# Source rows of the adjacency and item transfers at multiples of 256 bytes

## The chip, the cores and the metric

The kernel runs on the 8 cores of one Trainium2 chip. Each core computes 1,250 of the 10,000 rows of the result; the cores don't exchange anything. The metric is the device time in microseconds (us) of the slowest core.

## The reference

All arrays are fp32. What is computed, cut to what matters:

```python
h = jnp.maximum(_layernorm(x, axis=-1), 0.0)        # x: 10000 x 128
items = item_feat @ W_item.T + b_item               # 10000 x 128
users = h @ W_user.T + b_user                       # 10000 x 128
out = x + jax.nn.relu(adj @ items + users)          # adj: 10000 x 10000
```

The product of the adjacency matrix with `items` is nearly all of the work, and the adjacency matrix nearly all of the memory traffic: 50 MB for each core.

## The kernel before

**Layout.** Each core holds its share transposed: users (1,250 columns) along the free dimension, the items along the partitions, 78 tiles of 128 items and a tail of 16. The 1,250 users are cut into three PSUM banks of 416, 418 and 416 columns (`WIDTHS`), where the result accumulates over all tiles.

**Precision.** TensorE multiplies in fp32r. To keep fp32 accuracy each operand is split in a high and a low part: the high part is a copy rounded to fp32r (ScalarE), the low part the difference (VectorE). Each tile and bank gets three products: high weights with high adjacency, low weights with high adjacency, high weights with low adjacency.

**Pieces.** The adjacency matrix comes in pieces (`PIECES`), one DMA each, into a ring of six slots (`a_ring`, `A_SLOTS`, `SLOT` words each). There are 50 of them: 29 pairs of tiles (128 partitions x 2,500 words), 14 single tiles (1,250 words; the first pair and the last six pairs are cut in two) and, for the last six tiles, 7 end pieces by bank (1,248, 1,254, 832 and 416 words). ScalarE makes the high part into `high_ring` (four slots, `high_piece`, L291), VectorE the low part into `low_ring` (three slots, `low_piece`, L365), TensorE multiplies (L449). A slot of `a_ring` is free when VectorE is done with it (`low_done`), and only then SP issues the transfer of the piece six places on (`load_piece`, L261).

**Items.** The weights of the main product, `items`, are computed on the way in 13 groups of six tiles: their features come by DMA (`load_items`, L247, 768 words for each partition) into a ring of four slots, TensorE multiplies them by `W_item` (L442), VectorE adds the bias (L350), and both split the sum (L284, L357). The first group comes with `first_cols`.

**Order.** It is written out by hand: each engine runs over the pieces, and tables (`LOAD_BEFORE`, `H_BEFORE`, `BIAS_AFTER`, `H_AFTER`) say beside which piece a group of items is loaded, multiplied and split. All transfers are issued by SP on one queue: `first_cols`, `x_rows`, `later_cols`, then the pieces with the item groups between them (twelve groups, one ahead of about every third pair), and last the three stores of the result. The users' part (layer norm, transposes, product with `W_user`) is done by the 14th piece. At the end VectorE applies relu and adds x (`finish_bank`, L374), bank by bank.

**Sources in memory.** `adj_pairs` holds the pairs one behind the other, 128 rows of 2,500 words each (10,000 bytes); a single tile is the left or the right half of these rows. `adj_end` holds the last six tiles in 128 rows of 7,500 words (30,000 bytes), ordered by bank; an end piece is a range of columns. `item_cols` is one array of 128 rows of 9,984 words (39,936 bytes); a group is a range of 768 columns.

Of the kernel before, what the change touches and what calls it, by code (L numbers as in the profile page):

```python
# [19 lines left out]
P = 128  # L20
HID = 128
# [3 lines left out]
USERS = N_USER // CORES  # L25
TILES = N_ITEM // P
TAIL = N_ITEM - TILES * P
WIDTHS = (416, 418, 416)
BANKS = len(WIDTHS)
BANK_AT = [sum(WIDTHS[:b]) for b in range(BANKS)]  # L30
END_TILES = 6
PAIRS = (TILES - END_TILES) // 2
SINGLES = (0, *range(PAIRS - 6, PAIRS))

END_CUTS = ((3, 3), (3, 3), (3, 2, 1))
SLOT = max(2 * USERS, END_TILES * max(WIDTHS))

Piece = namedtuple("Piece", "tiles banks")
PIECES = []
# [10 lines left out]
N_PIECES = len(PIECES)  # L50
# [4 lines left out]
GROUP_SIZES = (END_TILES,) * (TILES // END_TILES)  # L55
GROUPS = len(GROUP_SIZES)
GROUP_TILE = [sum(GROUP_SIZES[:g]) for g in range(GROUPS)]
GROUP_PIECE = [next(i for i, piece in enumerate(PIECES) if t in piece.tiles) for t in GROUP_TILE]
GROUP_OF = [g for g, size in enumerate(GROUP_SIZES) for _ in range(size)]
GROUP_COLS = END_TILES * HID  # L60
LOAD_LEAD, H_LEAD, BIAS_LEAD, SPLIT_LEAD = 10, 10, 8, 5
ITEM_SLOTS, SUM_SLOTS, H_SLOTS = 4, 2, 3
# [47 lines left out]
def piece_width(piece):  # L110

    return sum(WIDTHS[b] for b in piece.banks)


def piece_cols(piece):
    return len(piece.tiles) * piece_width(piece)


def product_cols(piece, tile, b):

    at = (tile - piece.tiles[0]) * piece_width(piece) + BANK_AT[b] - BANK_AT[piece.banks[0]]
    return at, at + WIDTHS[b]
# [3 lines left out]
FIRST_COLS = {"w_item": HID, "b_item": HID, "items": GROUP_SIZES[0] * P}  # L126
# [6 lines left out]
    return [tensor[:, end - w:end] for end, w in zip(ends, widths.values())]  # L133


def build(nc, adj_pairs, adj_end, adj_tail, x_rows, item_cols, first_cols, later_cols, out):
    ctx = ExitStack()
    with ctx:
        def sb(name, shape, dt=F32):
            return ctx.enter_context(nc.sbuf_tensor(name, shape, dt))  # L140

        def sem(name):
            return ctx.enter_context(nc.semaphore(name))


        a_ring = sb("a_ring", [P, A_SLOTS * SLOT])
        high_ring = sb("high_ring", [P, HIGH_SLOTS * SLOT], F32R)
        low_ring = sb("low_ring", [P, LOW_SLOTS * SLOT], F32R)

# [4 lines left out]
        first = sb("first", [P, sum(FIRST_COLS.values())])  # L154
# [28 lines left out]
        item_in = [sem(f"item_in{s}") for s in range(ITEM_SLOTS)]  # L183
# [37 lines left out]
        def ring(tensor, slots, i):  # L221

            at = i % slots * SLOT
            return tensor[:, at:at + piece_cols(PIECES[i])]

        def group(tensor, slots, g):

            at = g % slots * GROUP_COLS
            return tensor[:, at:at + GROUP_SIZES[g] * HID]
# [11 lines left out]
        @block.sync  # L241
        def _(sp):
            def load_items(g):
                if g > ITEM_SLOTS:
                    sp.wait_ge(h_multiplied, g - ITEM_SLOTS + 1)
                at = GROUP_TILE[g] * P
                sp.dma_start(group(item_ring, ITEM_SLOTS, g),  # L247
                             item_cols[:, at:at + GROUP_SIZES[g] * P]).then_inc(item_in[g % ITEM_SLOTS], 16)

            def load_piece(i):  # L250
                if i >= A_SLOTS:
                    sp.wait_ge(low_done, i - A_SLOTS + 1)
                piece = PIECES[i]
                if len(piece.banks) == BANKS:
                    pair, half = divmod(piece.tiles[0], 2)
                    source = adj_pairs[pair * P:(pair + 1) * P, half * USERS:half * USERS + piece_cols(piece)]
                else:
                    at = END_TILES * BANK_AT[piece.banks[0]]
                    at += (piece.tiles[0] - (TILES - END_TILES)) * piece_width(piece)
                    source = adj_end[:, at:at + piece_cols(piece)]  # L260
                sp.dma_start(ring(a_ring, A_SLOTS, i), source).then_inc(a_in[i % A_SLOTS], 16)  # L261

            sp.dma_start(first[:, :], first_cols).then_inc(first_in, 16)  # L263
            sp.dma_start(xr[:, :], x_rows).then_inc(x_in, 16)  # L264
            sp.dma_start(later[:, :], later_cols).then_inc(later_in, 16)  # L265
            for i in range(N_PIECES):
                for g in range(1, GROUPS):
                    if LOAD_BEFORE[g] == i:
                        load_items(g)
                load_piece(i)  # L270
                if i == TAIL_LOAD:
                    sp.dma_start(tail_raw[:, :], adj_tail).then_inc(tail_in, 16)
            for b in range(BANKS):
                sp.wait_ge(bank_finished, b + 1)
                cols = slice(BANK_AT[b], BANK_AT[b] + WIDTHS[b])
                sp.dma_start(out[:, cols], xo[:, cols]).then_inc(out_stored, 16)
            sp.wait_ge(out_stored, BANKS * 16)
# [151 lines left out]
        def _(pe):  # L429
# [15 lines left out]
            def product(i, tile, weights, moving, b, start=False, stop=False):  # L445
                g = GROUP_OF[tile]
                at = g % H_SLOTS * GROUP_COLS + (tile - GROUP_TILE[g]) * HID
                lo, hi = product_cols(PIECES[i], tile, b)
                return nc.tensor.matmul(sums[b][:, 0:WIDTHS[b]], weights[:, at:at + HID], moving[:, lo:hi],  # L449
                                        start=start, stop=stop)  # L450
# [123 lines left out]
```

## Time and profile before

| | us |
|---|---|
| median of 3 runs | 186.16 |
| lowest and highest of the runs | 186.11, 187.12 |
| profiled execution, span of the slowest cores (2 and 4) | 187.7 |
| profiled execution, span of the fastest core (1) | 184.3 |

| busy, core 2 | us | share of the span |
|---|---|---|
| PE, matmuls | 172.7 | 92% |
| PEld, weight loads (beside PE) | 157.1 | 84% |
| DVE (VectorE) | 138.6 | 74% |
| ACT (ScalarE) | 113.2 | 60% |
| DMA queue, share of 16 engines | | 93% |

The profiled execution's own time is known by its cores' spans, the longest of which is 187.7 us. The span goes from the first to the last instruction. PE is a matmul unit that is pipelined: a busy PE is not PE at its peak. The chain of waits follows the work that ended last back from the last instruction, at each step to what released it; "DMA" in it is the time from a transfer's issue to its landing, with the time that it stood in the queue. The windows give the busy time of each engine in a stretch, the granted TensorE clock (1.00 is full), the mean busy share of the 16 DMA engines, and what they moved.

### The profile page before, as it was taken

How to read it: one execution, taken by the hardware profiler on the slowest of the kernel's cores; microseconds unless marked ns; L12 is line 12 of the kernel's file. 1: busy time of each engine (PE TensorE's matmuls, PEld its weight loads, DVE VectorE, ACT ScalarE, POOL GpSimd, SP SyncE). 2: the span in 40 equal slices, each digit the busy share in tenths (PEclk: the TensorE clock that was granted, in tenths of full speed). 3: DMA queues.
4: the chain of work that ended last, by engine and by line, in shares of the span. 5: the costliest groups of instructions: out<-in, count | busy, mean ns of one | idle time of the engine just before them, and what ended most of it. 6: DMA issues, size and time to landing. Idle time of an engine off the chain costs nothing.

```text
span 187.7 us, 2261 instructions; the slowest of 8 cores (184.3 to 187.7 us)
## 1 busy us (share of the span) xinstructions
PE 171.1 (91%) x896; PEld 155.9 (83%) x896; DVE 138.6 (74%) x107; ACT 113.3 (60%) x86; POOL 0.2 (0%) x4
## 2 busy tenths in 40 slices
PE   5649799999999999999999999979999999999993
PEld 4538687898997999978889878858979799999982
DVE  2286099669879778577597786769685699978883
ACT  3073479797793874656564464465545883866650
POOL 0000000000000000000000000000000000000000
PEclk9996999999999999999999999999999999999999
DMA  6999999999999999999999999999999868999932
GB/s 168 216 290 336 330 307 334 326 314 339 330 316 333 325 332 312 329 349 315 328 336 328 331 323 336 328 335 318 347 309 320 332 186 244 280 323 342 343 148 91
DMA packets 9833, 56.94 MB, mean 303 GB/s; under 512 B 1104, under 2 KB 1616, under 8 KB 6112
## 3 DMA queue, kind: packets, MB, share of 16 engines
q1 hardware_dynamic: 9824, 56.81, 92.8%
q8 instruction: 7, 0.11, 0.2%
q14 instruction: 2, 0.02, 0.1%
HBM read 56.16 MB, written 0.64 MB: 303 GB/s over the span
## 4 chain that ended last, share of the span: by engine, by line
DMA 69%; DVE 13%; ACT 7%; SPq 3%; issue 3%; PE 2%; DVEq 0%
DMA a_ring<-adj_pairs 65%; DVE low_ring L365 11%; ACT high_ring L291 7%; DMA a_ring<-adj_end 5%; PE sums L449 2%; SPq L261 2%; DVE h_sum L350 1%; SPq L247 1%; DVE h_low L357 1%; DVE xo L374 0%; SPq L265 0%; SPq L264 0%; SPq L263 0%; DVEq L364 0%; DVEq L348 0%
## 5 line engine op out<-in xcount | busy, mean ns | idle before, releaser
L365 DVE TENSOR_TENSOR low_ring<-a_ring,high_ring 128x2500 fp32r<-128x2500 f32 (+5 forms) x50 | 108.9, 2188 | 38.1 <-ACT high_ring L291 37.8
L291 ACT ACTIVATE high_ring<-a_ring 128x2500 fp32r<-128x2500 f32 (+5 forms) x50 | 91.1, 1834 | 56.5 <-DMA a_ring<-adj_pairs 52.5
L449 PE MATMUL sums<-high_ring,h_high 128*128 128x416 f32 (+1 forms) x234 | 55.4, 364 | 7.0 <-ACT high_ring L291 6.9
L449 PE MATMUL sums<-low_ring,h_high 128*128 128x416 f32 (+1 forms) x234 | 55.6, 367 | 2.7 <-DVE low_ring L365 2.7
L449 PE MATMUL sums<-high_ring,h_low 128*128 128x416 f32 (+1 forms) x234 | 53.2, 355 | 0.0
L449 PEld LDWEIGHTS sums<-high_ring,h_high 128*128 128x128 f32 x234 | 42.6, 191 | 11.5 <-issue 10.7
L449 PEld LDWEIGHTS sums<-low_ring,h_high 128*128 128x128 f32 x234 | 42.6, 191 | 10.9 <-DVE low_ring L365 10.2
L449 PEld LDWEIGHTS sums<-high_ring,h_low 128*128 128x128 f32 x234 | 44.6, 191 | 0.6
L442 PE MATMUL h_ps<-first,item_ring 128*128 128x128 f32 x144 | 17.8, 275 | 0.0
L442 PEld LDWEIGHTS h_ps<-first,item_ring 128*128 128x128 f32 x144 | 17.8, 191 | 0.1
L357 DVE TENSOR_TENSOR h_low<-h_sum,h_high 128x768 fp32r<-128x768 f32 x13 | 12.4, 952 | 0.9 <-ACT h_high L284 0.9
L284 ACT ACTIVATE h_high<-h_sum 128x768 fp32r<-128x768 f32 x13 | 10.9, 840 | 2.5 <-DVE h_sum L350 2.5
L350 DVE TENSOR_TENSOR h_sum<-h_ps,first 128x768 f32<-128x768 f32 x13 | 12.3, 950 | 0.0
L386 DVE BATCH_NORM_STATS2 stats<-xr 128x6 f32<-128x128 f32 x10 | 2.1, 278 | 6.1 <-DMA xr<-x_rows 6.1
L300 ACT ACTIVATE xo<-sums 128x512 f32<-128x512 f32 (+1 forms) x3 | 1.4, 527 | 7.9 <-PE sums L479 7.9
L442 PEld LDWEIGHTS h_ps<-first 128*128 128x128 f32 x12 | 2.6, 329 | 2.3 <-DMA first<-first_cols 2.3
L442 PE MATMUL h_ps<-first 128*128 128x128 f32 x12 | 2.9, 434 | 1.7 <-DMA first<-first_cols 1.7
L339 ACT ACTIVATE xr<-xr,shift,rstd 128x128 f32<-128x128 f32 x10 | 4.1, 481 | 0.0
L485 PE MATMUL aux<-tail_moving 128*128 128x416 f32 x7 | 2.8, 572 | 1.4 <-DVE tail_moving L380 1.4
L485 PEld LDWEIGHTS aux<-tail_moving 128*128 128x128 f32 x7 | 2.2, 326 | 1.5 <-DVE tail_moving L380 1.4
L316 ACT ACTIVATE tail_moving<-tail_raw 16x1250 fp32r<-16x1250 f32 x2 | 2.5, 1236 | 0.0
L518 PE MATMUL sums<-user_t,later 128*128 128x416 f32 (+1 forms) x6 | 2.3, 513 | 0.0
(29 smaller groups left out, 19.8 us busy)
## 6 DMA issues: line engine op xcount, KB each, us to landing
a_ring<-adj_pairs SPq DMA_DIRECT2D x29, 1250.0 KB, 21.3
a_ring<-adj_pairs SPq DMA_DIRECT2D x14, 625.0 KB, 8.7
item_ring<-item_cols SPq DMA_DIRECT2D x12, 384.0 KB, 21.8
a_ring<-adj_end SPq DMA_DIRECT2D x3, 624.0 KB, 9.0
a_ring<-adj_end SPq DMA_DIRECT2D x2, 627.0 KB, 8.6
xr<-x_rows SPq DMA_DIRECT2D x1, 640.0 KB, 7.1
first<-first_cols SPq DMA_DIRECT2D x1, 512.0 KB, 5.1
a_ring<-adj_end SPq DMA_DIRECT2D x1, 416.0 KB, 8.7
```

Source lines behind the costliest of these rows:

```text
L261: sp.dma_start(ring(a_ring, A_SLOTS, i), source).then_inc(a_in[i % A_SLOTS], 16)
L284: nc.scalar.activation(group(h_high, H_SLOTS, g), group(h_sum, SUM_SLOTS, g), ACT.Copy).then_inc(h_high_done, 1)
L291: nc.scalar.activation(ring(high_ring, HIGH_SLOTS, i), ring(a_ring, A_SLOTS, i), ACT.Copy).then_inc(high_done, 1)
L316: nc.scalar.activation(tail_moving[p:p + TAIL, :], tail_raw[:, :], ACT.Copy).then_inc(tail_high_done, 1)
L339: last = nc.scalar.activation(rows, rows, ACT.Relu, bias=shift[:, g:g + 1], scale=rstd[:, g:g + 1])
L350: nc.vector.tensor_tensor(group(h_sum, SUM_SLOTS, g).rearrange("p (t h) -> p t h", t=n), h_ps[g % 2][:, 0:n * HID].rearrange("p (t h) -> p ...
L357: nc.vector.tensor_tensor(group(h_low, H_SLOTS, g), group(h_sum, SUM_SLOTS, g), group(h_high, H_SLOTS, g).bitcast(F32), ALU.subtract).then ...
L365: nc.vector.tensor_tensor(ring(low_ring, LOW_SLOTS, i), ring(a_ring, A_SLOTS, i), ring(high_ring, HIGH_SLOTS, i).bitcast(F32), ALU.subtrac ...
L442: last = nc.tensor.matmul(h_ps[g % 2][:, cols], items[:, cols], w_item, start=True, stop=True)
L449: return nc.tensor.matmul(sums[b][:, 0:WIDTHS[b]], weights[:, at:at + HID], moving[:, lo:hi], start=start, stop=stop)
L485: nc.tensor.matmul(aux[:, 0:WIDTHS[0]], tail_moving[:, 0:P], tail_moving[:, 0:WIDTHS[0]], start=True, stop=True)
L518: nc.tensor.matmul(sums[b][:, 0:WIDTHS[b]], w_user, user_t[:, BANK_AT[b]:BANK_AT[b] + WIDTHS[b]], start=False, stop=False)
```

## The change

Three things change; all of them concern where data lies.

- `adj_pairs` and `adj_end` are replaced by one array, `adj_pieces`, in which each of the 50 pieces has a block of its own: 128 rows, one behind the other, each padded with zeros to a multiple of 64 words (256 bytes). The pitch of a pair's rows becomes 2,560 words (10,240 bytes), that of a single tile 1,280 (5,120 bytes), of the end pieces 1,280, 832 (as they are) and 448. The transfers read as many words as before and leave the padding out.
- `item_cols` is replaced by `item_groups`, where each group is a block of 128 rows of 768 words (3,072 bytes, a multiple of 256).
- `SLOT`, the size of a slot of the three rings on the chip, is rounded up from 2,508 words to 2,512 (10,048 bytes, a multiple of 64).

`adj_tail`, `x_rows`, `first_cols` and `later_cols` stay as they are. The instructions of all engines, their shapes, their order and their waits stay the same.

```diff
-SLOT = max(2 * USERS, END_TILES * max(WIDTHS))
+SLOT = -(-max(2 * USERS, END_TILES * max(WIDTHS)) // 16) * 16

+def pitch(cols):
+    return -(-cols // 64) * 64
+
+
+PIECE_AT = [sum(P * pitch(piece_cols(piece)) for piece in PIECES[:i]) for i in range(N_PIECES + 1)]
...
             def load_items(g):
                 if g > ITEM_SLOTS:
                     sp.wait_ge(h_multiplied, g - ITEM_SLOTS + 1)
-                at = GROUP_TILE[g] * P
                 sp.dma_start(group(item_ring, ITEM_SLOTS, g),
-                             item_cols[:, at:at + GROUP_SIZES[g] * P]).then_inc(item_in[g % ITEM_SLOTS], 16)
+                             item_groups[g * P:(g + 1) * P, :]).then_inc(item_in[g % ITEM_SLOTS], 16)
 
             def load_piece(i):
                 if i >= A_SLOTS:
                     sp.wait_ge(low_done, i - A_SLOTS + 1)
-                piece = PIECES[i]
-                if len(piece.banks) == BANKS:
-                    pair, half = divmod(piece.tiles[0], 2)
-                    source = adj_pairs[pair * P:(pair + 1) * P, half * USERS:half * USERS + piece_cols(piece)]
-                else:
-                    at = END_TILES * BANK_AT[piece.banks[0]]
-                    at += (piece.tiles[0] - (TILES - END_TILES)) * piece_width(piece)
-                    source = adj_end[:, at:at + piece_cols(piece)]
+                cols = piece_cols(PIECES[i])
+                source = adj_pieces[PIECE_AT[i]:PIECE_AT[i + 1]].rearrange("(p c) -> p c", p=P)[:, 0:cols]
                 sp.dma_start(ring(a_ring, A_SLOTS, i), source).then_inc(a_in[i % A_SLOTS], 16)
...
+    groups = item.T[:, :whole].reshape(HID, GROUPS, GROUP_COLS).transpose(1, 0, 2)
+    shared = {"item_groups": groups.reshape(GROUPS * HID, GROUP_COLS), "first_cols": np.concatenate([first[k] for k in FIRST_COLS], axis=1),
...
+        tiles = adj_t[:whole].reshape(TILES, P, USERS)
+        pieces = np.zeros(PIECE_AT[-1], f)
+        for i, piece in enumerate(PIECES):
+            lo = BANK_AT[piece.banks[0]]
+            part = tiles[list(piece.tiles), :, lo:lo + piece_width(piece)].transpose(1, 0, 2).reshape(P, -1)
+            pieces[PIECE_AT[i]:PIECE_AT[i + 1]].reshape(P, -1)[:, :part.shape[1]] = part
```

## Rows read from the trace of the kernel before

**Rows 1.** The list of cores, and parts 1 to 3 of core 2's page.
```profile
core 1: 184.3 us, clock 0.991
core 2: 187.7 us, clock 0.991
...
PE   5659898999999999999999889999999999999993
...
DMA  6999999999999999999999999999999879999922
GB/s 202 208 300 329 341 305 327 329 327 326 327 318 335 332 331 325 316 344 324 321 334 315 332 340 323 321 341 322 341 322 315 314 178 252 304 325 338 349 111 91
...
HBM read 56.16 MB, written 0.64 MB: 303 GB/s over the span
```

**Rows 2.** The chain of waits, core 2: start us, us, what (the last part).
```profile
43.57 20.36 DMA a_ring<-adj_pairs
...
63.95 2.31 ACT high_ring L291
...
66.28 2.77 DVE low_ring L365
...
122.83 22.00 DMA a_ring<-adj_pairs
...
149.96 0.04 issue
150.00 4.86 PE sums L449 x24
154.87 1.34 PE h_ps L442 x12
156.20 20.83 PE sums L449 x108
...
178.51 6.14 PE sums L449 x30
```

**Rows 3.** Windows, core 2: length; PE, PEld, DVE, ACT, POOL busy; clock, DMA share, GB/s.
```profile
20.00:150.00 130.00, 124.02 (x665) 112.11 (x664) 99.11 (x52) 85.52 (x58) 0.00 (x0) 1.00 0.99 327
45.00:60.00 15.00, 14.82 (x78) 13.04 (x76) 12.59 (x7) 10.66 (x9) 0.00 (x0) 1.00 0.98 323
120.00:135.00 15.00, 14.50 (x78) 13.11 (x77) 11.40 (x6) 7.63 (x5) 0.00 (x0) 1.00 1.00 335
150.00:160.00 10.00, 9.99 (x57) 9.86 (x58) 10.00 (x9) 6.82 (x6) 0.00 (x0) 1.00 0.84 215
165.00:175.00 10.00, 10.00 (x53) 9.61 (x53) 7.75 (x7) 6.25 (x5) 0.00 (x0) 1.00 0.98 335
```

**Rows 4.** SP's waits; lines L247, L261, L291, L365: ns min/median/max, first and last start.
```profile
SPq L261 <- DVE low_ring L365: 145.0, 44, 7.3
...
L247 SPq DMA_DIRECT2D item_ring<-item_cols x12: 452/634/711, 3.4 to 132.8; - x12
...
L261 SPq DMA_DIRECT2D a_ring<-adj_pairs x43: 327/328/739, 2.1 to 160.8; - x43
...
L291 ACT ACTIVATE high_ring<-a_ring x50: 540/2291/2304, 12.6 to 180.9; 128x2500 fp32r<-128x2500 f32 x29, 128x1250 fp32r<-128x1250 f32 x14, 128x1248 fp32r<-128x1248 f32 x3, 128x1254 fp32r<-128x1254 f32 x2
...
L365 DVE TENSOR_TENSOR low_ring<-a_ring,high_ring x50: 583/2761/2766, 14.3 to 182.6; 128x2500 fp32r<-128x2500 f32 x29, 128x1250 fp32r<-128x1250 f32 x14, 128x1248 fp32r<-128x1248 f32 x3, 128x1254 fp32r<-128x1254 f32 x2
```

**Rows 5.** The DMA queue from 120 to 135 us, and from 165 to 175 us, core 2.
```profile
q1 hardware_dynamic: 674, 5.01, 99.1%
...
item_ring<-item_cols SPq DMA_DIRECT2D x1, 384.0 KB, 16.6
...
DMA packets 753, 3.35 MB, mean 335 GB/s; under 512 B 85, under 2 KB 85, under 8 KB 752
...
q1 hardware_dynamic: 752, 3.34, 97.7%
```

More of the change, by code:

```diff
@@ L133, in columns, with build @@
     return [tensor[:, end - w:end] for end, w in zip(ends, widths.values())]
-def build(nc, adj_pairs, adj_end, adj_tail, x_rows, item_cols, first_cols, later_cols, out):
+def build(nc, adj_pieces, adj_tail, x_rows, item_groups, first_cols, later_cols, out):
     ctx = ExitStack()
@@ L535 @@
         x, adj, L0_gnn_item_feat, L0_gnn_W_item, L0_gnn_b_item, L0_gnn_W_user, L0_gnn_b_user))
-    whole, paired = TILES * P, PAIRS * 2 * P
+    whole = TILES * P
     item_tail = np.zeros((HID, P), f)
@@ L547 @@
     later = {"w_user": wu.T, "identity": np.eye(P, dtype=f), "item_tail": item_tail, "b_tail": b_tail, "mask": mask}
-    shared = {"item_cols": item.T[:, :whole], "first_cols": np.concatenate([first[k] for k in FIRST_COLS], axis=1),
+    groups = item.T[:, :whole].reshape(HID, GROUPS, GROUP_COLS).transpose(1, 0, 2)
+    shared = {"item_groups": groups.reshape(GROUPS * HID, GROUP_COLS), "first_cols": np.concatenate([first[k] for k in FIRST_COLS], axis=1),
               "later_cols": np.concatenate([later[k] for k in LATER_COLS], axis=1)}
@@ L554 @@
         adj_t = adj[c * USERS:(c + 1) * USERS].T
-        end = adj_t[paired:whole].reshape(END_TILES, P, USERS).transpose(1, 0, 2)
+        tiles = adj_t[:whole].reshape(TILES, P, USERS)
[4 more added lines that the diff above has]
+            pieces[PIECE_AT[i]:PIECE_AT[i + 1]].reshape(P, -1)[:, :part.shape[1]] = part
         rows = np.zeros((XPAD, HID), f)
@@ L558 @@
         own = {
-            "adj_pairs": adj_t[:paired].reshape(PAIRS, 2, P, USERS).transpose(0, 2, 1, 3).reshape(PAIRS * P, 2 * USERS),
-            "adj_end": np.concatenate([end[:, :, at:at + w].reshape(P, END_TILES * w)
-                                       for at, w in zip(BANK_AT, WIDTHS)], axis=1),
+            "adj_pieces": pieces,
             "adj_tail": adj_t[whole:],
@@ L567 @@
     nc = bacc.Bacc("TRN2", target_bir_lowering=False, num_devices=CORES)
-    names = ("adj_pairs", "adj_end", "adj_tail", "x_rows", "item_cols", "first_cols", "later_cols")
+    names = ("adj_pieces", "adj_tail", "x_rows", "item_groups", "first_cols", "later_cols")
     args = [nc.dram_tensor(k, in_maps[0][k].shape, F32, kind="ExternalInput").ap() for k in names]
```

## The prediction

> **What bounds the kernel now.** I read the list of cores first, then the page of core 2, its chain of waits, the windows by stage, and last the DMA queue in two stretches. Times are of core 2, one of the two slowest at 187.7 us; the fastest, core 1, ends at 184.3 us [rows 1].
>
> The page shows two resources near their limit: DMA at 9 tenths in nearly every slice from the third on, moving 315 to 344 GB/s in most, and PE at 9 tenths in most slices [rows 1]. The chain of waits tells which of them sets the end, and when. From 43.57 to 149.96 us it is four times the same figure, of which the rows show the first and the last: a pair transfer of 20.36 to 22.00 us (issue to landing), then ScalarE's split of 2.31 us, then VectorE's subtraction of 2.77 us, which frees the slot for the next transfer. From 150.00 us on it is PE alone, 4.86, 1.34, 20.83 and at last 6.14 us, up to the last addition [rows 2]. So there is a **DMA stage** up to about 150 us and a **PE stage** of some 35 us behind it.
>
> Is the 20 to 22 us latency or rate? Up to six transfers are in flight, and the DMA engines are 99% busy from 20 to 150 us, at 327 GB/s [rows 3]. The transfers stand in a queue, so it is rate. PE confirms this: its busy time in that window is 124.02 us, 5.98 us less than the window. From 150 to 160 us it falls short by 0.01 us and from 165 to 175 us by nothing, while DMA drops to 215 GB/s in the first of these, because slots come free too late for it [rows 3].
>
> A faster DMA stage therefore brings forward the start of the PE stage one for one, until PE's 5.98 us are used up. What the transfers gain behind 150 us is worth nothing: PE doesn't wait for them.
>
> **What the change does, part by part.**
>
> *Instructions.* Every engine executes the same instructions in the same order; SP's issues only name other sources. The issue of an adjacency transfer takes 328 ns, that of an item group 634 ns in the median, and SP waits 145.0 us for VectorE's subtractions in all [rows 4]. An issue that took twice as long would be hidden by that wait: 0. At the start, a difference of 0.3 us on the two early item issues, the first of them at 3.4 us, would show only if the queue ran dry; ACT's first split starts at 12.6 us [rows 4]. I take 0.
>
> *The slot size*, from 2508 to 2512 words (10,032 to 10,048 bytes, now a multiple of 64). Of before, every second slot begins 16 bytes off a multiple of 32 relative to the ring's start. ScalarE's splits have a median of 2291 and a maximum of 2304 ns, VectorE's subtractions 2761 and 2766 ns over all slots [rows 4]: no engine distinguishes between slots. 0. The write side of the transfers can't be told apart by slot in these rows; it goes into the term for the rate.
>
> *The starts of the adjacency rows.* A pair row is 10,000 bytes at a pitch of 10,000, so that its start lies 16p modulo 256 for partition p: on average 120 bytes behind a multiple of 256. After, the pitch is 10,240 and this remainder is 0. The bytes that are wanted stay the same. Upper bound of the gain: if the whole DMA stage ran at the best 15 us window. It moved 327 GB/s in the mean, and 335 in the best window, from 120 to 135 us [rows 3]; 335 / 327 is 2.5%, of 130 us 3.2 us, which PE's 5.98 us can follow. Bound on the other side: the slowest of these windows, 45 to 60 us with 323 GB/s [rows 3], would cost 1.2%, 1.6 us. Between these the nearest row is one that has the supposed fault in a stronger form. From 165 to 175 us nearly all rows are 5,000, 4,992 or 5,016 bytes long (half rows of a pair, and the end pieces with their pitch of 30,000), and start as far off as the pair rows; the bytes ahead of the start would be 120 in 5,000 instead of 120 in 10,000, 1.2% more per useful byte. Measured there: 3.34 MB in 97.7% of 16 engines x 10 us = 156.3 us, 21.4 bytes per ns of an engine. In the window from 120 to 135 us, mostly of pair rows: 5.01 MB in 99.1% of 16 x 15 us = 237.8 us, 21.1 [rows 5]. The rows with twice the offset per byte move 1.4% faster, not 1.2% slower. I take 0 for the alignment.
>
> The Trainium skill, page "DMA: Bandwidth & Descriptors", section "How a descriptor splits into AXI transactions", says against this that a transfer that starts off a multiple of 256 bytes fetches from the multiple below, and that the unused bytes cost beats: an estimate by it is 120 / 10,000 = 1.2% of the DMA stage. The comparison of the two stretches [rows 5] does not bear it out, though it doesn't exclude it, since the item groups are in the one stretch and not in the other.
>
> *The item groups.* These rows (3,072 bytes) already start at multiples of 256, with a pitch of 39,936 = 156 x 256 bytes. Only their distance changes: a group becomes one contiguous block. There are 12 of these transfers beside the first [rows 4], 12 x 128 x 3,072 bytes = 4.7 of the 56.16 MB [rows 1]. If the whole difference between 327 GB/s (with item groups) and 335 (without, 165 to 175 us) [rows 3] were due to their distance, it would be the same 3.2 us. But a stretch with items also has shorter rows, and 335 is reached from 120 to 135 us too, with an item transfer issued in it [rows 3, 5]. I take a tenth: 0.3 us. A loss is excluded here: a contiguous block is what the pair transfers already read.
>
> *Sum.* 0 + 0 + 0 - 0.3 = -0.3 us on the profiled 187.7, so 187.4. The profiled execution is 1.5 us above the median of the runs, 186.16; the same difference there gives 185.9.
>
> **Rivals.**
>
> *The offset rows cost reads (faster).* If the bytes ahead of each row were really read at the memory, and this limits the rate, the DMA stage of 130 us gains 1.2%, 1.6 us, and the item blocks up to as much again, until the bound of 3.2 us. Time: 184.6, and 183.0 at the bound. For it: all 16 engines are full and PE waits 5.98 us for them. Against it: the two stretches of [rows 5].
>
> *Aligned rows collide (slower).* Before, the 16 engines read rows of a solid block, whose starts take all sixteen multiples of 16 bytes below 256. After, every row of a pair starts at a multiple of 2,048 bytes (10,240 = 5 x 2,048), those of singles and many end pieces at one of 1,024 (5,120 = 5 x 1,024). If the memory serves neighbouring addresses by different parts, engines that start rows together now meet at the same part more often. A row for a crowded memory is the slice at 23.5 to 28.2 us: DMA at 9 tenths, but 305 GB/s [rows 1] instead of 327, 6.7% less. Over the whole DMA stage this would be 130 x 0.072 = 9.4 us; a fifth of it is 1.9 us and gives 188.0. The case decides from a loss of rate of 0.7% (0.93 us) on. Against it: a pair row takes an engine 10,000 / 21.1 = 474 ns in the mean, and each engine goes on to its next row when it is done, so that they need not start rows together; and the opening loads, whose pitches of 4,096 and 5,120 bytes would have this fault, are mixed with others too soon to tell.
>
> The same page of the Trainium skill, section "Latency and other measured facts", reports for very large row pitches (512 KiB and up) that a power of two loses rate and that 192 bytes of padding don't restore it, and offers a few KiB of padding or a contiguous layout. By it neither 10,000 nor 10,240 would be at fault, and the padding would bring nothing; no run here shows such pitches.
>
> *The change doesn't do what it says.* Where the source tensors begin isn't in the trace. If adj_pieces didn't begin at a multiple of 256 bytes, all rows would have one common offset. The time would stay at 186.2; this lies inside the forecast.
>
> **How the numbers follow.** No measurable difference, centre 185.9: 0.50. Faster by the read side, 184.6: 0.30. Slower by collisions, 188.0 or more: 0.20. About 0.5% (0.93 us, 185.2 to 187.1) is what a measurement of this kernel can tell from no change. The range goes from 183.3 to 188.0: below lies only the gain at its full bound, above only a collision of more than a fifth of its bound, together no more than 2 in 10.
>
> **What would show it.** Right: from 20 to 150 us some 327 GB/s as before, the pair transfers of the chain at 20 to 22 us, PE short of the window by some 6 us, the PE stage beginning at 149 to 151 us. The alignment rival: 331 GB/s and more in this window, and PE short by 4.5 us or less. The collisions: full share at under 324 GB/s, bytes per ns of an engine below 21. If only the windows with item groups get faster, it is their layout. If DMA is faster but the end stands still, the split into two stages is wrong.

## The result, and the profile after

| | us |
|---|---|
| before, median of 4 runs | 186.55 (186.11 to 187.12) |
| after, median of 4 runs | 184.48 (184.21 to 185.88) |
| ratio after / before | 0.989, 95% interval 0.985 to 0.992 |

The changed kernel is 1.1% faster, some 2.1 us. The forecast had been no measurable change, 185.9 us, within a range of 183.3 to 188.0; the time lies in the range, but beside the first rival's 184.6.

Before two traces are compared, a reading that the prediction got wrong. It took the 187.7 us of the profiled span for a time 1.5 us above the median. But the metric is longer than the slowest core's span: for the profiled execution of the changed kernel it is 185.88 us at a span of 183.9 us. The profile of before thus shows an execution of about 189.7 us (187.7 and the same 2.0 us, an estimate), 3 us above the median of before. In the experiments below the kernel before took 189.5 us on one chip and 186.7 to 187.1 on three others: chips differ by more than the effect. So what the first profile and the one after say of each other has to be confirmed between runs of one chip.

The list of cores, changed kernel:

```profile
core 4: 183.1 us, clock 0.990
...
core 6: 183.9 us, clock 0.988
```

The page of core 6, parts 1 and 2: PE's row and DMA's rows in 40 slices.

```profile
PE 167.2 (91%) x896; PEld 156.8 (85%) x896; DVE 138.4 (75%) x107; ACT 113.2 (62%) x86; POOL 0.2 (0%) x4
...
DMA  4899999999999999999999999999999969999922
GB/s 148 206 327 314 335 341 328 343 344 324 347 314 324 367 336 324 339 335 328 346 332 326 334 341 344 343 336 334 332 331 327 314 195 302 313 310 337 391 79 93
```

The chain of waits of core 6 (start us, us, what), answering to [rows 2]:

```profile
56.65 22.07 DMA a_ring<-adj_pieces
...
87.41 21.80 DMA a_ring<-adj_pieces
...
114.34 19.76 DMA a_ring<-adj_pieces
...
139.22 0.04 issue
139.27 1.41 PE sums L449 x6
140.68 1.34 PE h_ps L442 x12
142.01 10.25 PE sums L449 x54
152.27 1.34 PE h_ps L442 x12
153.60 27.37 PE sums L449 x144
```

The windows (length; PE, PEld, DVE, ACT, POOL busy; clock, DMA share, GB/s), core 6 and then the first of them on core 4, answering to [rows 3]:

```profile
20.00:150.00 130.00, 123.71 (x680) 115.45 (x680) 101.78 (x54) 87.70 (x61) 0.00 (x0) 1.00 0.99 331
150.00:160.00 10.00, 10.00 (x59) 9.92 (x59) 9.90 (x9) 6.77 (x6) 0.00 (x0) 1.00 0.94 292
```

```profile
20.00:150.00 130.00, 126.03 (x688) 116.75 (x687) 103.21 (x56) 89.06 (x62) 0.00 (x0) 1.00 1.00 333
```

The shape is the forecast's: transfers of 20 to 22 us one behind the other, then PE alone to the end. The same 130 us window holds 680 and 688 matmuls, where core 2 of before had 665, at 331 and 333 GB/s instead of 327 [rows 3]. That points to the DMA stage; how much of the difference is the chip's can't be read from these two profiles; by the table behind the experiments it is about half.

Two things are not as forecast. On core 6 PE stands alone from 139.22 us on, not from 149 to 151 us, and yet the end comes only 3.8 us sooner than on core 2 of before: where the last link from DMA to PE lies is no measure of the gain. And the two stages had been read from core 2 alone. On core 4 of before, just as slow with 187.7 us, the chain goes on through a transfer that lands only at 181.13 us, and leaves PE its last 2.50 us:

```profile
172.48 8.65 DMA a_ring<-adj_end
...
182.20 2.50 PE sums L449 x12
```

So what transfers gain behind 150 us is not worth nothing on every core; no run here prices it.

### The profile page after: what moved, and what is told of

Its sections match the earlier page's. It is cut to its first block, busy times and chain, and to the rows that moved or that the text cites. A ratio compares the mean times of both kernels' runs of the same rounds, so it can differ in the third digit from the quotient of the medians.

```text
span 183.9 us, 2261 instructions; the slowest of 8 cores (179.7 to 183.9 us)
## 1 busy us (share of the span) xinstructions
PE 167.2 (91%) x896; PEld 156.8 (85%) x896; DVE 138.4 (75%) x107; ACT 113.2 (62%) x86; POOL 0.2 (0%) x4
## 4 chain that ended last, share of the span: by engine, by line
DMA 56%; PE 23%; DVE 8%; ACT 6%; SPq 3%; issue 2%; DVEq 0%
DMA a_ring<-adj_pieces 56%; PE sums L449 21%; DVE low_ring L365 8%; ACT high_ring L291 6%; SPq L261 1%; PE h_ps L442 1%; SPq L253 1%; DVE h_sum L350 1%; DVE xo L374 0%; SPq L265 0%; SPq L264 0%; SPq L263 0%; DVEq L364 0%
## 5 line engine op out<-in xcount | busy, mean ns | idle before, releaser
L365 DVE TENSOR_TENSOR low_ring<-a_ring,high_ring 128x2500 fp32r<-128x2500 f32 (+5 forms) x50 | 108.8, 2187 | 33.5 <-ACT high_ring L291 33.0
L291 ACT ACTIVATE high_ring<-a_ring 128x2500 fp32r<-128x2500 f32 (+5 forms) x50 | 91.4, 1834 | 50.8 <-DMA a_ring<-adj_pieces 50.5
L449 PE MATMUL sums<-low_ring,h_high 128*128 128x416 f32 (+1 forms) x234 | 54.4, 362 | 2.1 <-DVE low_ring L365 1.9
L449 PEld LDWEIGHTS sums<-high_ring,h_high 128*128 128x128 f32 x234 | 43.1, 191 | 10.0 <-issue 9.4
L449 PEld LDWEIGHTS sums<-low_ring,h_high 128*128 128x128 f32 x234 | 43.3, 191 | 7.2 <-DVE low_ring L365 6.7
L479 PE MATMUL sums<-later,xr 128*128 128x128 f32 x10 | 1.3, 275 | 1.7 <-DMA later<-later_cols 1.7
L479 PEld LDWEIGHTS sums<-later,xr 128*128 128x128 f32 x10 | 1.1, 140 | 1.9 <-issue 1.9
```

The source lines that it names most:

```text
L291: nc.scalar.activation(ring(high_ring, HIGH_SLOTS, i), ring(a_ring, A_SLOTS, i), ACT.Copy).then_inc(high_done, 1)
L365: nc.vector.tensor_tensor(ring(low_ring, LOW_SLOTS, i), ring(a_ring, A_SLOTS, i), ring(high_ring, HIGH_SLOTS, i).bitcast(F32), ALU.subtrac ...
L479: last = nc.tensor.transpose(to[:, k * P:(k + 1) * P], xr[:, g * HID:(g + 1) * HID], ident)
```

## The experiments

Each ratio is to the kernel before, measured beside the variant on the same chip, with its 95% interval. The pitch is the distance in memory from the start of one row to the start of the next. Four theories: T1, the item layout; T2, rows that start at multiples of 256 bytes; T3, the slots on the chip; later T5, the pitch of the rows.

### One part at a time

The slots alone:

```diff
-SLOT = max(2 * USERS, END_TILES * max(WIDTHS))
+SLOT = -(-max(2 * USERS, END_TILES * max(WIDTHS)) // 16) * 16
```

> Only the slots of the three rings are rounded up to 2512 words; all sources as before. Three theories on the 1.1% that the change brought. T1 (item layout): the twelve item transfers got cheaper because a group is one contiguous block. T2 (adjacency starts): the pieces got cheaper because rows start at multiples of 256 bytes. T3 (slots): the destination of every second piece no longer lies 16 bytes off. T1 and T2 expect no change here: ratio 0.997 to 1.003, some 327 GB/s from 20 to 150 us. T3 expects 0.989 and 334 GB/s.

Measured: 1.001 (0.9985 to 1.0036). T3 is out.

The item groups alone:

```diff
-                             item_cols[:, at:at + GROUP_SIZES[g] * P])
+                             item_groups[g * P:(g + 1) * P, :])
```

> Only the item groups are blocks of their own; adjacency sources and slots as before. T1 (item layout) expects nearly the whole gain: ratio 0.989 to 0.992, some 333 GB/s from 20 to 150 us. T2 (adjacency starts) and T3 (slots) expect 0.997 to 1.000, that is at most the 0.3 us that the prediction put down to the items.

Measured: 0.9986 (0.9961 to 1.0011), at most a small part of the gain. T1 falls as the main cause. The mean of the eight cores' spans tells a little more than the slowest core: over the runs that the ratio uses it is 185.7 us, and 186.2 for the kernel before, so the mean core gains 0.5 us from the item groups.

The adjacency pieces alone, in padded blocks:

```diff
-                    source = adj_pairs[pair * P:(pair + 1) * P, half * USERS:half * USERS + piece_cols(piece)]
...
-                    source = adj_end[:, at:at + piece_cols(piece)]
+                source = adj_pieces[PIECE_AT[i]:PIECE_AT[i + 1]].rearrange("(p c) -> p c", p=P)[:, 0:cols]
```

> Only the adjacency pieces have blocks of their own with padded rows; item source and slots as before. T2 (adjacency starts) expects 0.989 to 0.992: 1.2% of a DMA stage of 130 us is 1.6 us. T1 (item layout) expects 0.997 to 1.003.

Measured: 0.9915 (0.9882 to 0.9948). This is most of the whole change's ratio. The DMA queue from 20 to 150 us (packets, MB, share of 16 engines), first with the slots alone, then with the adjacency blocks alone, each on its slowest core, same chip:

```profile
q1 hardware_dynamic: 6099, 42.31, 98.4%
```

```profile
q1 hardware_dynamic: 6144, 42.49, 99.6%
```

0.4% more bytes in the same time. The two lines are of one core each; in the means of the eight cores it is 42.43 and 42.55 MB at 98.4% and 99.5%. The engines of the two cores shown are idle for 0.4% of the window instead of 1.6%, but move 42.49 / (0.996 x 16 x 130) = 20.5 bytes per ns of busy time instead of 42.31 / (0.984 x 16 x 130) = 20.7: part of the idle time saved is spent in slower packets.

The blocks without padding:

```diff
 def pitch(cols):
-    return -(-cols // 64) * 64
+    return -(-cols // 1) * 1
```

(items and slots as before here; the lines shown are against the changed kernel)

> The adjacency pieces have blocks of their own, but rows follow one another without padding (pitch 10,000 bytes for a pair, 5,000 for a single tile, 4,992 and 5,016 for end pieces); items and slots as before. For pairs this is the source of before, so only single tiles and end pieces differ. If the starts at multiples of 256 matter (T2), it is slower than the padded blocks by 1%, at a ratio of 0.998 to 1.002; if blocks matter and not starts, it equals the padded blocks; by T1 both are at 0.997 to 1.003.

Measured: 1.0031 (1.0007 to 1.0056). Blocks alone bring nothing; they even cost 0.3%, a little more than any theory had expected. So the pitch of the rows or their start matters. Up to here T2 had the main result of each run in advance.

### Start or pitch

The whole change again, as the measure for its variants:

> The changed kernel, once more, beside its variants. T2 (adjacency starts) expects 0.986 to 0.992 again, and from 20 to 150 us DMA engines that are busy 100% of the time instead of 99%.

Measured: 0.9903 (0.9873 to 0.9932).

All rows shifted to 240 bytes behind a multiple of 256:

```diff
-adj_pieces[PIECE_AT[i]:PIECE_AT[i + 1]]
+adj_pieces[PIECE_AT[i] + 60:PIECE_AT[i + 1] + 60]
```

> The changed kernel with one edit: the whole adjacency array is shifted by 60 words, so that every row starts 240 bytes behind a multiple of 256; pitches, blocks, padding, items and slots stay. T2 says that what lies ahead of a start costs reads: 240 bytes on every row of 10,000 instead of 120 in the mean of before, 2.4% of the DMA stage of 130 us or 3 us against the changed kernel. It expects it slower than before by some 1%, ratio 1.003 to 1.015. The rival T4 (the padded blocks as such, their pitch or their place, bring the gain) expects the ratio of the changed kernel, 0.986 to 0.992.

Measured: 0.9903 (0.9877 to 0.9928), the same as without the shift. T2 expected at least 1.003. It has fallen: with all rows at the same place, 240 bytes behind a multiple of 256 does as well as 0. The trace says the same. Windows from 20 to 150 us, slowest core of each, first unshifted and then shifted:

```profile
20.00:150.00 130.00, 126.74 (x693) 117.39 (x692) 103.17 (x56) 89.12 (x61) 0.00 (x0) 1.00 1.00 332
```

```profile
20.00:150.00 130.00, 124.79 (x667) 115.95 (x666) 103.11 (x55) 88.95 (x61) 0.00 (x0) 0.99 0.99 333
```

332 and 333 GB/s, and 334.5 and 333.9 in the means of the eight cores. (The second has fewer matmuls in this window, at a mean granted clock of 0.99 instead of 1.00.)

Rows at multiples of 64 bytes:

```diff
-    return -(-cols // 64) * 64
+    return -(-cols // 16) * 16
```

> The changed kernel with rows at multiples of 64 bytes instead of 256: a pair's pitch is 10,048 bytes, so that starts lie 0, 64, 128 or 192 bytes behind a multiple of 256, 96 in the mean. If 256 is the unit (T2), four fifths of the adjacency's gain go, 0.994 to 1.000. If 64 bytes are enough, 0.986 to 0.992.

Measured: 1.0005 (0.998 to 1.0031). The gain is gone. T2 had expected this too, with 0.994 to 1.000, and for the wrong reason, as the shifted run shows.

Rows at odd multiples of 256 bytes:

```diff
-    return -(-cols // 64) * 64
+    return (-(-cols // 64) | 1) * 64
```

> The changed kernel with every pitch an odd multiple of 256 bytes (a pair's is 10,496 = 41 x 256 instead of 10,240 = 5 x 2,048). If the rows of the changed kernel collide in the memory and give back part of the gain, this one is faster than it by 0.3% or more, ratio under 0.985. If there are no collisions, it is the same as the changed kernel within 0.2%.

Measured: 0.9987 (0.9956 to 1.0017). Both expectations of this run missed. Every row still starts at a multiple of 256, and the gain is gone all the same. Nor is it better than the changed kernel, as the collision rival would have it. Together with the shift this says that a multiple of 256 is neither needed at the start nor enough in the pitch. What the variants with the gain share is a pair's pitch of 10,240 (and a single tile's of 5,120).

### Which pitch

Odd multiples of 512 bytes, of 1,024, and multiples of 4,096:

```diff
-    return -(-cols // 64) * 64
+    return (-(-cols // 128) | 1) * 128
```

> The changed kernel with every pitch of the adjacency pieces an odd multiple of 512 bytes (pair: 21 x 512 = 10,752; single tile: 5,632). T2 (start at a multiple of 256) has fallen: a shift by 240 bytes kept the gain, pitches of odd multiples of 256 lost it. T5: what counts is the power of two in the pitch, that is how the rows that the 16 engines read at the same time lie to each other. If 512 is enough, ratio 0.986 to 0.992; if 1,024 or more is wanted, 0.995 to 1.000, which is the item groups' part alone. T6, a rival: pairs at 10,240 were an accident of this one size, then all other pitches are at 0.995 to 1.000.

```diff
-    return -(-cols // 64) * 64
+    return (-(-cols // 256) | 1) * 256
```

> The same with odd multiples of 1,024 bytes (pair: 11 x 1,024 = 11,264; single tile: 5,120 as in the changed kernel). T5 with a unit of up to 1,024: ratio 0.986 to 0.992. If 2,048 is wanted (as in the pair's 10,240 = 5 x 2,048) or T6 holds: 0.994 to 0.999.

```diff
-    return -(-cols // 64) * 64
+    return -(-cols // 1024) * 1024
```

> The same with multiples of 4,096 bytes (pair: 12,288; single tile and end pieces of three tiles: 8,192; the last two: 4,096). T5: the gain stays, ratio 0.986 to 0.992, or grows, 0.980 to 0.986, if a larger power of two separates the engines' rows further. T6: 0.995 to 1.000. The prediction's rival of collisions says: rows that all start at the same place within 4,096 bytes crowd one part of the memory, ratio over 1.00, and under 324 GB/s from 20 to 150 us.

Measured: 1.0012 (0.9993 to 1.0032), 0.9917 (0.989 to 0.9944) and 1.0256 (1.023 to 1.0281). An odd multiple of 512 has no gain, an odd multiple of 1,024 has it. T6, that 10,240 is an accident, is out: 11,264 does it too. The third is 2.6% slower, which neither T5 nor T6 had expected; the collision rival had the direction. Where? Windows of its slowest core (columns as above), and of the slowest core of the whole change:

```profile
7.00:16.00 9.00, 4.63 (x24) 3.73 (x23) 6.47 (x26) 3.82 (x7) 0.00 (x0) 0.89 0.98 212
20.00:150.00 130.00, 123.23 (x666) 114.74 (x666) 98.54 (x52) 86.03 (x58) 0.00 (x0) 0.98 0.99 332
150.00:165.00 15.00, 15.00 (x86) 14.88 (x85) 14.39 (x12) 10.07 (x10) 0.00 (x0) 1.00 0.92 247
```

```profile
7.00:16.00 9.00, 6.26 (x25) 5.68 (x25) 6.28 (x25) 4.75 (x7) 0.00 (x0) 1.00 1.01 306
...
150.00:165.00 15.00, 15.00 (x86) 14.88 (x85) 13.90 (x11) 10.38 (x9) 0.00 (x0) 1.00 0.99 309
```

From 20 to 150 us, where mostly pair rows are read (pitch 12,288 = 3 x 4,096), both move 332 GB/s (the unchanged line of the whole change stands above), so the rival's "under 324 GB/s" missed. The rate is lost where single tiles are read, whose pitch became 8,192: 212 instead of 306 GB/s from 7 to 16 us, at a DMA share of 0.98, and 247 instead of 308 in the means of the eight cores. Busy engines and few bytes are what the prediction's rival described; that rows meet at one part of the memory is its explanation, and no run shows it. From 150 to 165 us, again with single tiles, it is 247 instead of 309 at a share of 0.92, so there some of it is engines without work.

### Pairs or single tiles

The variants with the gain also had the single tiles at 5,120. The last run leaves only the pairs at their old 10,000:

```diff
-    return -(-cols // 64) * 64
+    return cols if cols == 2 * USERS else -(-cols // 64) * 64
```

> The changed kernel with one edit: a pair's rows follow one another at 10,000 bytes, as before; single tiles and end pieces keep their pitch of 5,120, item groups and slots are as changed. In all variants that kept the gain the single tiles had the pitch of 5,120, in all that lost it they had another. T7 (the pairs' pitch, 29 of 50 transfers and most of the DMA stage, carries the adjacency's part): ratio 0.995 to 1.000, what the item groups bring alone. T8 (the single tiles' pitch carries it, at the two ends of the DMA stage where singles are read): ratio 0.988 to 0.993.

Measured: 0.9997 (0.997 to 1.0024). T8 is out, and T7's number came: single tiles at 5,120 are not enough, and without the pairs' pitch there is no gain. Whether the pairs' pitch is enough by itself isn't shown, as no run pads the pairs and leaves the single tiles. The slowest core, 7, and core 1 of the same execution, 20 to 150 us:

```profile
20.00:150.00 130.00, 124.80 (x670) 113.77 (x670) 100.61 (x53) 86.63 (x60) 0.00 (x0) 1.00 0.97 327
```

```profile
20.00:150.00 130.00, 126.21 (x685) 116.59 (x684) 103.79 (x56) 89.26 (x62) 0.00 (x0) 1.00 0.98 335
```

The 327 GB/s of core 7 look like the rate of the kernel before, but the other seven cores move 331 to 335 GB/s, in a kernel without the gain. One core doesn't settle a difference of this size.

All variants, by the pitch of a pair's rows in bytes:

| pair pitch | largest power of two in it | single tile's pitch | item blocks | ratio |
|---|---|---|---|---|
| 10,000, blocks unpadded | 16 | 5,000 | no | 1.0031 |
| 10,000, others padded | 16 | 5,120 | yes | 0.9997 |
| 10,048 | 64 | 5,056 | yes | 1.0005 |
| 10,496 | 256 | 5,376 | yes | 0.9987 |
| 10,752 | 512 | 5,632 | yes | 1.0012 |
| 11,264 | 1,024 | 5,120 | yes | 0.9917 |
| 10,240 | 2,048 | 5,120 | yes | 0.9903 |
| 10,240, all shifted by 240 | 2,048 | 5,120 | yes | 0.9903 |
| 10,240 | 2,048 | 5,120 | no | 0.9915 |
| 12,288 | 4,096 | 8,192 | yes | 1.0256 |

No variant beats the changed kernel.

### The DMA stage on all cores

Means over the eight cores of the profiled execution, 20 to 150 us: rate, share of the DMA queue, and what PE's busy time lacks of the 130 us.

| chip | variant | ratio | GB/s | queue | PE lacks, us |
|---|---|---|---|---|---|
| 0 | slots alone | 1.001 | 327.4 | 98.4% | 5.0 |
| 0 | item groups alone | 0.9986 | 328.6 | 98.2% | 4.7 |
| 0 | adjacency blocks unpadded | 1.0031 | 326.5 | 98.3% | 5.0 |
| 0 | adjacency blocks padded | 0.9915 | 328.4 | 99.5% | 4.3 |
| 6 | pair pitch 10,048 | 1.0005 | 331.6 | 98.2% | 4.1 |
| 6 | 10,496 | 0.9987 | 332.1 | 99.0% | 4.4 |
| 6 | 10,240, the whole change | 0.9903 | 334.5 | 99.4% | 3.6 |
| 6 | 10,240, shifted | 0.9903 | 333.9 | 98.7% | 3.9 |
| 15 | 10,752 | 1.0012 | 332.2 | 99.0% | 4.2 |
| 15 | 11,264 | 0.9917 | 332.9 | 99.3% | 3.7 |
| 15 | 12,288 | 1.0256 | 332.1 | 99.2% | 5.7 |
| 9 | 10,000, others padded | 0.9997 | 331.8 | 98.1% | 4.5 |

The profile of before has 326.9 GB/s in this mean, the one after 334.2. But on chips 6, 9 and 15 the variants without the gain move 331.6 to 332.2, so 4.7 to 5.3 of the 7.3 GB/s come without it. The item groups, which these variants have too, bring 1.2 of them on chip 0 (328.6 against 327.4). That leaves about half of the step for the chip, an estimate. On one chip, the variants with the gain move 0.3% (chip 0, against the slots alone), 0.5 to 0.9% (chip 6) and 0.2% (chip 15, against 10,752) more than those without it. Of 130 us that gives an estimate of 0.3 to 1.1 us, while the medians of the same variants differ by 1.2 to 1.7 us. And the item groups alone reach 328.6 GB/s, as much as the padded adjacency blocks with their 328.4, without their gain. What goes with the gain on each chip is PE's idle time: with one execution of each, and 12,288 left out, PE lacks 0.2 to 0.8 us less than in the neighbours without it. So the windows point to the DMA stage and show only part of the gain; where the rest lies isn't shown.

## Why the prediction was right and wrong

**The time: in the range, but not by the forecast's reasons.** 184.48 us lies between 183.3 and 188.0 because the range was drawn wide enough for the faster rival, which had a chance of 0.30. The central claim, no measurable difference, did not come true: the interval of the ratio, 0.985 to 0.992, excludes it.

**The two stages: right on the slowest cores shown, too simple for all.** The chain after is again DMA and then PE. On each chip PE lacks less of the 130 us in the variants with the gain. But the start of the PE stage moved by some 11 us for an end 3.8 us sooner, and on core 4 of before transfers still stand in the chain up to 181.13 us.

**Instructions and slots at nothing: right.** 1.001 (0.9985 to 1.0036) for the slots.

**The item groups at 0.3 us: consistent.** The run gives 0.9986, or 0.3 us of 189.5, but its interval holds nothing as well. The mean core's 0.5 us says that the part is real; the price of a tenth of 3.2 us was a guess that came out near.

**The adjacency rows at 0: wrong, and this is the step that failed.** Alone they brought 0.9915, or 1.6 us of 189.5. The step compared pair rows with half rows and end pieces [rows 5] and called these "one that has the supposed fault in a stronger form". That was true of the supposed fault only, the bytes ahead of a start. In the relation of the rows to each other the two stretches don't differ in the way that turned out to matter: neither pitch was a multiple of 1,024. The shifted run agrees with its answer on the start; it could say nothing on the pitch, and I let it stand for the whole edit. It was also a comparison between two stretches of which only one has item groups.

**The faster rival: right in size, wrong in cause.** It gave 1.6 us by 120 bytes fetched in vain for each 10,000, and the adjacency part measured 1.6 us. A shift that made it 240 bytes for each row cost nothing. So the agreement was a coincidence. The estimate of 1.2% had been worked out from the Trainium skill, page "DMA: Bandwidth & Descriptors", section "How a descriptor splits into AXI transactions"; the trace does not bear it out, as by the same estimate the shifted kernel should have lost some 3 us.

**The slower rival: not here, but its signs exist at another size.** Rows at multiples of 2,048 lost nothing but gained; single rows at a pitch of 8,192 do lose, with 212 GB/s instead of 306 on the slowest cores. The Trainium skill, same page, section "Latency and other measured facts", tells of a loss at row pitches that are large powers of two from 512 KiB on; here a loss shows at 8,192 bytes. Whether it is the same effect isn't shown.

**The conversion to the median: wrong, without effect on the range.** As told above, the profiled execution was some 3.5 us above the median, not 1.5; only differences were carried over, so the forecast doesn't depend on it. But the rates of that profile were those of a slower execution than the timed ones.

**The marks set beforehand.** For the alignment rival they were 331 GB/s and more, and PE short by 4.5 us or less. Core 4 has 333 and 3.97 us, core 6 has 331 and 6.29. They can't tell: on chips 6, 9 and 15 four variants without the gain pass both marks in the mean of the eight cores, with 331.6 to 332.2 GB/s and 4.1 to 4.5 us. The marks had been set against a profile of a slower execution.

**What stays open** is how a pair pitch of 10,240 or 11,264 helps. On chip 0 the queue's share rises from 98.4% to 99.5% with the adjacency blocks alone. But on chip 6 the shifted variant keeps the gain at 98.7%, and the pitch of 10,496 has 99.0% without it. Whether the 16 engines drift apart less, so that a transfer's last row lands sooner, was not tried; nor whether the pairs at 12,288 would gain with the single tiles left at 5,120; nor whether pitches of the single tiles other than 5,120 share in the loss at 10,048, 10,496 and 10,752, where both pitches changed at once.

## What to carry to other kernels

Where loads from memory set the pace, the pitch of the rows in memory can be a knob of about 1% that costs no instruction. Here 10,240 and 11,264 bytes brought it for rows of 10,000, their neighbours did not, and a pitch of 8,192 for short rows cost far more: so measure a few pitches rather than trust a rule. Compare variants with the kernel before on the same chip, and rates over all eight cores. Take one row of the trace for a proxy only of the cause that it isolates; an edit that changes start, pitch and block at once needs a bound for each of them. When a rival's number comes true, test its cause as well, here by one run that shifts all rows.

## What was not expected of the hardware

A shift of all adjacency source rows by 240 bytes doesn't change the time (0.9903 and 0.9903). Pair pitches of 10,496 and 10,752 bytes (with 5,376 and 5,632 for single tiles) are 1% slower than 10,240 and 11,264 (with 5,120): 0.9987 and 1.0012 against 0.9903 and 0.9917. A pitch of 8,192 bytes for rows of 5,000 takes a third of the rate from 7 to 16 us on the slowest core (212 against 306 GB/s), a fifth in the mean of the eight (247 against 308). And the same kernel takes 189.5 us on one chip and 186.7 on another.
